# Two heads in one 32-row band of a weighed attention result, in a decoder layer on one core

### What does this kernel compute?

```python
# self-attention, after xn = layernorm(x) * gamma + beta
AC = jnp.einsum('bihd,bjhd->bhij', q + u, k)
BD = _relative_shift(jnp.einsum('bihd,jhd->bhij', q + v, p))
attn = jax.nn.softmax((AC + BD) / math.sqrt(d), axis=-1)      # 512 x 512 for each head
out = jnp.einsum('bhij,bjhd->bihd', attn, val).reshape(b, s, d) @ Wf + bf
# cross-attention
dots = jnp.einsum('bhnd,bhmd->bhnm', q, k) * SCALE
attn = jax.nn.softmax(dots, axis=-1)                          # 512 x 77 for each head
out = jnp.einsum('bhnm,bhmd->bhnd', attn, v).transpose(0, 2, 1, 3).reshape(b, n, DIM) @ wo.T + bo
```

### Which lines change?

The value block of an odd head holds its eight columns and its column of ones at columns 9 to 17 instead of 0 to 8. An even and an odd head are then accumulated into the same PSUM band: the even one starts the sum and the odd one adds to it, where the other's columns are zeros. `out_T`, `turn_out` and `norm` of self-attention run once for two heads, on twice the useful columns. In cross-attention a query tile's result takes 256 columns instead of 512, so the copy is half as wide, and two turns are made instead of four; the multiplication of `norm` is split into two. The value blocks are filled in two copies by GpSimd, one for the even heads and one for the odd, where self-attention had four and cross-attention one. The number of weighing matmuls is the same.

```diff
+def half_band(bands, a):
+    return bands.rearrange("p j (w a) c -> p j w a c", a=2)[:, :, :, a, (HD + 1) * a:BAND]
...
-                    for j in range(QB):
-                        pool.tensor_copy(vz[:, it % 2, j, :, 0:HD],
-                                         v_all[:, 4 * b + j, BAND * g:BAND * g + BAND]
-                                         .rearrange("p (r d) -> p r d", r=4)).then_inc(s_vz, 1)
+                    for a in range(2):
+                        pool.tensor_copy(half_band(vz[:, it % 2], a)[:, :, :, 0:HD],
+                                         v_all[:, 4 * b:4 * b + QB, BAND * g:BAND * g + BAND]
+                                         .rearrange("p j (w a d) -> p j w a d", w=2, a=2)[:, :, :, a, :]
+                                         ).then_inc(s_vz, 1)
...
-                def out_T(blk):
-                    v.wait_ge(s_pv, blk + 1)
-                    v.tensor_copy(oT[:, blk % 2, :], psO[:, 0:P]).then_inc(s_oT, 1)
+                def out_T(two):
+                    v.wait_ge(s_pv, 2 * two + 2)
+                    v.tensor_copy(oT[:, two % 2, :], psO[:, 0:P]).then_inc(s_oT, 1)
...
-                    v.wait_ge(s_trO, blk + 1)
-                    v.reciprocal(rinv[:, blk % 2, :].rearrange("p (r a) -> p r a", a=1),
-                                 n[:, :, HD:HD + 1]).then_inc(s_rinv, 1)
-                    v.wait_ge(s_rinv, blk + 1)
-                    v.tensor_tensor(attn[:, QB * b:QB * b + QB, lane:lane + HD], n[:, :, 0:HD],
-                                    rinv[:, blk % 2, :].rearrange("p (r a) -> p r a", a=1)
-                                    .to_broadcast([P, QB, HD]), ALU.mult).then_inc(s_norm, 1)
+                    inv = rinv[:, two % 2, :].rearrange("p (r a x) -> p r a x", r=4, x=1)
+                    v.wait_ge(s_trO, two + 1)
+                    v.reciprocal(inv, n[:, :, :, HD:HD + 1]).then_inc(s_rinv, 1)
+                    v.wait_ge(s_rinv, two + 1)
+                    v.tensor_tensor(attn[:, QB * b:QB * b + QB, lane:lane + 2 * HD]
+                                    .rearrange("p r (a d) -> p r a d", a=2), n[:, :, :, 0:HD],
+                                    inv.to_broadcast([P, QB, 2, HD]), ALU.mult).then_inc(s_norm, 1)
...
-                    if s >= 12 and s % 4 == 0 and (s - 12) // 4 < HEADS:
-                        norm((s - 12) // 4)
+                    if s >= 16 and s % 8 == 0 and (s - 16) // 8 < HEADS // 2:
+                        norm((s - 16) // 8)
...
-                    if s >= 10 and s % 4 == 2 and (s - 10) // 4 < HEADS:
-                        out_T((s - 10) // 4)
+                    if s >= 14 and s % 8 == 6 and (s - 14) // 8 < HEADS // 2:
+                        out_T((s - 14) // 8)
...
-                    if blk:
-                        pe.wait_ge(s_norm, blk)
+                    if blk >= 2:
+                        pe.wait_ge(s_norm, blk // 2)
...
-                                             probT[:, blk % 2, r, j, :], start=j == 0, stop=j == QB - 1)
+                                             probT[:, blk % 2, r, j, :], start=j == 0 and h % 2 == 0,
+                                             stop=j == QB - 1 and h % 2 == 1)
...
-                    if s >= 11 and s % 4 == 3 and (s - 11) // 4 < HEADS:
-                        turn_out((s - 11) // 4)
+                    if s >= 15 and s % 8 == 7 and (s - 15) // 8 < HEADS // 2:
+                        turn_out((s - 15) // 8)
...
# cross-attention
-                    act.activation(o2T[:, k % 2, :, :], psum[:, bankO, :].rearrange("p (g i) -> p g i", g=HG),
+                    act.activation(o2T[:, k % 2, :, :], psum[:, bankO, 0:2 * P].rearrange("p (g i) -> p g i", g=2),
                                    ACT.Copy).then_inc(s["oT"], 1)
...
-                    v.tensor_tensor(at2[:, bass.ds(T * b + k, 1), :].rearrange("p a (h d) -> p (a h) d", h=H),
-                                    n[:, :, 0:HD], rin[:, k % 2, :].rearrange("p (h a) -> p h a", a=1)
-                                    .to_broadcast([P, H, HD]), ALU.mult).then_inc(s["at2"], 1)
+                    for g in range(2):
+                        last = v.tensor_tensor(at2[:, bass.ds(T * b + k, 1), g * P // 2:(g + 1) * P // 2]
+                                               .rearrange("p x (a r d) -> p (x r) a d", a=2, r=4),
+                                               n[:, 4 * g:4 * g + 4, :, 0:HD],
+                                               inv[:, 4 * g:4 * g + 4, :, :].to_broadcast([P, 4, 2, HD]), ALU.mult)
+                        last.then_inc(s["at2"], 1)
...
-                            last = pe.matmul(psum[BAND * r:BAND * r + BAND, bankO, g * P:(g + 1) * P],
+                            last = pe.matmul(psum[BAND * r:BAND * r + BAND, bankO, h * P:(h + 1) * P],
                                              v2z[:, k % 2, 4 * g + r, :],
-                                             pT[:, u % 2, 4 * a + r, :], start=True, stop=True)
+                                             pT[:, u % 2, 4 * a + r, :], start=a == 0, stop=a == 1)
...
-                    for g in range(HG):
+                    for g in range(2):
                         last = pe.transpose(psum[:, bankN, g * P:(g + 1) * P], o2T[:, k % 2, g, :], ident[:])
```

More of the change, by code:

```diff
@@ L149, in self_attention @@
         oT = sb("oT", [P, 2, P])
-        rinv = sb("rinv", [P, 2, 4])
+        rinv = sb("rinv", [P, 2, 8])
         psA = [psum[:, k, :] for k in range(2)]
@@ L316, in _ @@
                 pool.wait_ge(zeroed, 1)
-                pool.memset(vz[:, :, :, :, HD:HD + 1], 1.0).then_inc(zeroed, 1)
+                for i in range(2):
+                    for a in range(2):
+                        pool.memset(half_band(vz[:, i], a)[:, :, :, HD:HD + 1], 1.0).then_inc(zeroed, 1)
                 pool.wait_ge(epsm, 1)
@@ L320, in _ @@
                 pool.wait_ge(kz_zero, 1)
-                pool.wait_ge(zeroed, 2)
+                pool.wait_ge(zeroed, 5)
                 pool.wait_ge(rs, 2)
@@ L470, in shift, with norm @@
                                     ALU.subtract).then_inc(s_sub_even, 1)
-                def out_T(blk):
-                    v.wait_ge(s_pv, blk + 1)
-                    v.tensor_copy(oT[:, blk % 2, :], psO[:, 0:P]).then_inc(s_oT, 1)
-                def norm(blk):
-                    it, k, h, r = place(QB * blk)
-                    b, lane = it // HG, BAND * (it % HG) + HD * h
-                    n = psO[:, P:2 * P].rearrange("p (r c) -> p r c", r=4)
-                    v.wait_ge(s_trO, blk + 1)
-                    v.reciprocal(rinv[:, blk % 2, :].rearrange("p (r a) -> p r a", a=1),
-                                 n[:, :, HD:HD + 1]).then_inc(s_rinv, 1)
-                    v.wait_ge(s_rinv, blk + 1)
-                    v.tensor_tensor(attn[:, QB * b:QB * b + QB, lane:lane + HD], n[:, :, 0:HD],
-                                    rinv[:, blk % 2, :].rearrange("p (r a) -> p r a", a=1)
-                                    .to_broadcast([P, QB, HD]), ALU.mult).then_inc(s_norm, 1)
+                def out_T(two):
+                    v.wait_ge(s_pv, 2 * two + 2)
+                    v.tensor_copy(oT[:, two % 2, :], psO[:, 0:P]).then_inc(s_oT, 1)
+                def norm(two):
+                    it, k, h, r = place(2 * QB * two)
+                    b, lane = it // HG, BAND * (it % HG) + HD * h
+                    n = psO[:, P:2 * P].rearrange("p (r c) -> p r c", r=4)[:, :, 0:2 * HD + 2].rearrange(
+                        "p r (a c) -> p r a c", a=2)
+                    inv = rinv[:, two % 2, :].rearrange("p (r a x) -> p r a x", r=4, x=1)
[5 more added lines that the diff above has]
+                                    inv.to_broadcast([P, QB, 2, HD]), ALU.mult).then_inc(s_norm, 1)
                 def first_stack(m):
@@ L631, in weigh @@
                         pe.wait_ge(ve, B)
-                    if blk:
-                        pe.wait_ge(s_norm, blk)
+                    if blk >= 2:
+                        pe.wait_ge(s_norm, blk // 2)
                     if k == 0:
-                        pe.wait_ge(zeroed, 2)
-                        pe.wait_ge(s_vz, 4 * it + 4)
+                        pe.wait_ge(zeroed, 5)
+                        pe.wait_ge(s_vz, 2 * it + 2)
                     for j in range(QB):
@@ L639, in weigh, with turn_out @@
                             last = pe.matmul(psO[BAND * r:BAND * r + BAND, 0:P], vz[:, it % 2, j, h, :],
-                                             probT[:, blk % 2, r, j, :], start=j == 0, stop=j == QB - 1)
+                                             probT[:, blk % 2, r, j, :], start=j == 0 and h % 2 == 0,
+                                             stop=j == QB - 1 and h % 2 == 1)
                     last.then_inc(s_pv, 1)
-                def turn_out(blk):
-                    pe.wait_ge(s_oT, blk + 1)
-                    pe.transpose(psO[:, P:2 * P], oT[:, blk % 2, :], ident[:]).then_inc(s_trO, 1)
+                def turn_out(two):
```

(31 more changed lines are left out.)

### What did one profiled run look like?

How to read it: one execution, slowest core, us unless ns; L and a number is a source line. 1 busy time by engine, 2 the same in 40 slices (tenths; PEclk the granted TensorE clock), 3 DMA queues, 4 the chain that set the end, 5 groups by cost and what they waited for, 6 DMA issues and landing times. The chain is left out here.

```text
span 735.0 us, 16467 instructions
## 1 busy us (share of the span) xinstructions
PE 677.4 (92%) x5692; PEld 504.4 (69%) x5692; DVE 569.0 (77%) x1431; ACT 570.8 (78%) x875; POOL 350.5 (48%) x357
## 2 busy tenths in 40 slices
PE   4889999999999999999999788999689999999993
PEld 1356666676666666666777646888668888888882
DVE  5666888878888788887888488887765777787877
ACT  3657888788887888878865488999468999999993
POOL 4537667786677766777688413224100321233300
PEclk9579999999999999999999999999869999999997
DMA  3899999999999999999992200000004121122101
GB/s 125 315 392 359 400 377 383 381 367 390 366 387 376 372 386 371 383 378 365 388 377 119 60 1 1 2 0 1 1 1 144 61 87 47 67 86 86 58 2 58
DMA packets 34435, 156.50 MB, mean 213 GB/s; under 512 B 5995, under 2 KB 12447, under 8 KB 16959
## 3 DMA queue, kind: packets, MB, share of 16 engines
q1 hardware_dynamic: 33503, 154.56, 55.7%
q10 hardware_dynamic: 864, 1.05, 0.5%
HBM read 83.04 MB, written 72.56 MB: 212 GB/s over the span
## 5 line engine op out<-in xcount | busy, mean ns | idle before, releaser
L299 POOL TENSOR_SCALAR neg<-neg,nmax 128x512 f32<-128x512 f32 x128 | 214.4, 1675 | 98.1 <-DVE nmax L463 95.0
L463 DVE CUSTOM_DVE_ANT_0 neg<-psum,bd 128x512 f32<-128x512 f32 x256 | 175.3, 688 | 64.9 <-PE psum L615 63.0
L362 ACT ACTIVATE staged<-psum 128x1024 f32<-128x1024 f32 x121 | 124.3, 1027 | 53.5 <-PE psum L601 51.9
L369 ACT ACTIVATE probT<-psum 128x512 f32<-128x512 f32 x256 | 150.6, 596 | 18.4 <-PE psum L623 16.1
L623 PE MATMUL psum<-ident,neg 128*128 128x128 f32 x1024 | 155.3, 274 | 3.1 <-POOL neg L299 1.8
L623 PEld LDWEIGHTS psum<-ident,neg 128*128 128x128 f32 x1024 | 126.6, 141 | 31.1 <-issue 8.9
L615 PE MATMUL psum<-ksz,qus 128*128 128x512 f32 x256 | 135.4, 529 | 0.0
L1508 DVE TENSOR_TENSOR hl<-hf,hh 128x512 fp32r<-128x512 f32 x128 | 93.7, 737 | 38.1 <-ACT hh L1457 35.3
L1453 ACT ACTIVATE hf<-psum,b 128x512 f32<-128x512 f32 x128 | 88.6, 692 | 12.4 <-PE psum L1604 5.5
L1457 ACT ACTIVATE hh<-psum,b 128x512 fp32r<-128x512 f32 x128 | 87.5, 683 | 0.0
L601 PE MATMUL psum<-pos,qvs 32*128 32x512 f32 x256 | 64.6, 509 | 15.7 <-issue 10.4
(11 more groups left out here) (169 smaller groups left out, 1133.1 us busy)
## 6 DMA issues: line engine op xcount, KB each, us to landing
bd_rows<-staged SPq DMA_DIRECT2D x64, 1026.0 KB, 5.6
bd<-bd_rows SPq DMA_DIRECT2D x64, 1024.0 KB, 8.9
share<-gate_rows SPq DMA_DIRECT2D x8, 1024.0 KB, 4.7
bd_rows<-staged SPq DMA_DIRECT2D x64, 64.1 KB, 5.8
w<-in_w SPq DMA_DIRECT2D x16, 256.0 KB, 3.0
out<-final SPq DMA_DIRECT2D x4, 256.0 KB, 2.2
wst<-in_wst SPq DMA_DIRECT2D x1, 520.0 KB, 7.0
xr<-in_x SPq DMA_DIRECT2D x2, 256.0 KB, 5.5
```

The lines of the kernel that those rows point to most:

```text
L299: pool.tensor_scalar(neg[:, n % NEGS, :], neg[:, n % NEGS, :], nmax[:, n % NEGS:n % NEGS + 1], None, ALU.subtract).then_inc(s_sub, 1)
L362: act.activation(staged[:, 2 * hp:2 * hp + 2, r, 1:ROW], psD, ACT.Copy).then_inc(s_row, 1)
L369: act.activation(probT[:, blk % 2, n % 4, :, :], psT[n % 2].rearrange("p (j i) -> p j i", j=QB), ACT.Exp, scale=-1.0).then_inc(s_exp, 1)
L463: v.tensor_tensor_reduce(neg[:, n % NEGS, :], psA[n % 2], bd[:, h % RING, n % QB, :], -SCALE, HUGE, ALU.add, ALU.min, nmax[:, n % NEGS:n % ...
```

### How long did it take before?

| What | Value |
|---|---|
| median of 3 runs | 735.62 us (lowest 734.42) |
| profiled execution | 736.8 us, its span 735.0 us |
| PE busy | 677.4 us (92%) |
| DVE, ACT busy | 569.0 us (77%), 570.8 us (78%) |
| POOL busy | 350.5 us (48%) |
| DMA, whole span | 156.50 MB, mean 213 GB/s |

### What was predicted before the run?

TensorE was taken to set the pace in both attentions, with the DMA engines close behind in self-attention. 5.5 us there plus 3.2 us in cross-attention made 8.7 us, 735.6 to about 727 us; range 724 to 732, at worst 739.

### Faster or slower?

New time over old: 0.988, so faster.

After the change the kernel takes 726.5 us, median of 4 runs (725.53 to 728.82), against 735.25 us before: 0.988 of the time, 95% interval 0.9849 to 0.991. Of the four executions before, one took 1585.87 us, more than twice the other three (734.42 to 735.62); without it the median before is 734.89 us and the difference 8.4 us. The profiled execution took 725.53 us, its span is 723.8 us.

What follows compares the result with a forecast made beforehand.

Steps and rivals of the forecast that it cites:

- 724 with everything given back: Whole kernel, low end of the range: all the time of the dropped turns is gained, none lost to the DMA engines.
- 732 with self-attention held by the DMA engines: Whole kernel, slower case: the reads of position scores set self-attention's pace; 732 us, no chance given.
- Self-attention was put at 5.5 us: Self-attention: gain taken as 5.5 us, from 8.3 us for dropped turns, part of which may return as a gap.
- cross-attention was put at 3.2 us: Cross-attention: two fewer turns give about 0.2 us per query tile; over 16 tiles 3.2 us.
- TensorE sets the pace, so VectorE's halved copies are off the path: Middle of self-attention: TensorE busy 174.95 of 180 us, VectorE mostly waits, so its halved copies and normalisations count for nothing.
- 32 turns of 0.26 us, 8.3 us: Self-attention: each dropped turn of a result held TensorE's order for 0.26 us; 32 over 64 heads give 8.3 us.
- The DMA engines, 0.99 busy, hold part of it back: Self-attention: at 379 GB/s and unchanged bytes, little room before reads of position scores set the pace; 5.5 us taken.
- ScalarE's narrower copy: Cross-attention: the copy of 0.598 us, half as wide, should free about 0.25 us, so ScalarE does not become the limit.
- room for a second multiplication: Cross-attention: VectorE's second multiplication adds perhaps 0.1 us to one of 0.292 us, and VectorE has the room.

### Why was the prediction right in its sum and wrong in three of its steps?

The main cause of the 8.75 us: turns of the result that leave TensorE's order, in both attentions, and one copy of VectorE per group of four heads that stood in front of work for which TensorE waits. The profiles before and after differ by 5.17 us in self-attention (from the third pair of heads to the last) and by 3.46 us in cross-attention. With the turns alone put back into the new kernel, self-attention lost 2.92 us and cross-attention 3.17 us; with the copies alone put back, 2.26 us and 0.13 us. Together that is 5.18 of the 5.17 us that self-attention had gained, and 3.30 of 3.46 us in cross-attention.

Two periods are named below. Self-attention works through its heads in pairs, and the pairs take two times in turn: 10.28 and 12.78 us before, 10.05 and 12.60 us after. Cross-attention goes by query tiles, of 4.25 us before and 4.03 us after.

**Forecast and outcome.** About 727 us was forecast, 724 with everything given back and 732 with self-attention held by the DMA engines; 726.5 us was measured, 0.988 of before (0.9849 to 0.991). Self-attention was put at 5.5 us and gained 5.17; cross-attention was put at 3.2 us and gained 3.46. The second was right by its reasons. The first was right by luck: it was 8.3 us for the turns, less 2.8 us for the DMA engines, and nothing for VectorE's copies, where the runs show 2.92 us for the turns, nothing for the DMA engines and 2.26 us for the copies.

**"TensorE sets the pace, so VectorE's halved copies are off the path": the first step that failed.** TensorE is busy for 97% of the middle of self-attention, and most of the time VectorE waits for it. But once in each group of four heads the order is the other way round: TensorE stands for 0.72 us until VectorE has made the stacked queries for the next position scores. VectorE's copy of a head's result came right before that stack and held it for 0.20 us. With the copies put back alone, the gap went from 0.74 to 0.93 us, the pairs of heads that hold it from 12.60 back to the 12.78 us of before, and the kernel took 729.88 us. The gap takes 0.72 us of a period of 23 us, which a share of 97% has room for, and it could be seen before, in the list of waits from 60 to 380 us (us in total, times, longest):

```profile
PE psum L601 <- issue: 9.4, 13, 0.7
```

L601 are the position scores. The list names no engine as the cause; in the code the position scores of a new group wait for the stack.

**"32 turns of 0.26 us, 8.3 us": the second step that failed.** The length was nearly right: from the turns of a unit to the position scores it is 0.75 us with the turn of the result and 0.53 without, so a turn holds 0.22 us. The count was wrong. Every second dropped turn stood in front of the 0.72 us gap and ran inside it for nothing. With all 32 put back, the pairs of heads without the gap went from 10.05 to 10.28 us, as before, and those with it stayed at 12.60 us: 2.92 us from the third pair on, not 8.3. What the start of TensorE's next instruction says about an instruction's price held only where no wait stood behind it.

**"The DMA engines, 0.99 busy, hold part of it back": the third step that failed.** This was to turn 8.3 us into 5.5. With half of the reads left out the DMA share fell from 1.00 to 0.79 and the pairs of heads still took 10.05 and 12.59 us. The Trainium skill, page "Perfetto Trace Analysis", section "Identifying the Most-Contended Engine", says that the occupancy of 16 DMA engines misleads, and that one should look at the HBM utilization instead. The first half agrees with this case: a share of 1.00 cost nothing. For the second half, the page's peak for a core's memory bandwidth, in its section "Engine Utilization", is 358 GB/s, and the 385 GB/s of this stage are 108% of it. In its section "Roofline" the same page of the Trainium skill calls more than 100% normal for a kernel on a single core and gives about 120% as its practical ceiling. By that the stage lay below its ceiling; the run with half of the reads, in which neither period changed by more than about 0.01 us, agrees. The list of waits of the kernel after shows five copies of ScalarE that waited for earlier writes, 5.3 us in all from 60 to 380 us; neither kernel's list names a transfer as what TensorE waits for.

**Cross-attention: right.** The forecast was that TensorE has no idle time there, so that each of the two dropped turns of a query tile gives its place back, 0.2 us a tile. TensorE is busy for 30.00 of 30 us; four turns held 0.41 us and two hold 0.20, and the tile went from 4.25 to 4.03 us. That ScalarE's narrower copy (0.598 to 0.383 us) is not what gains was shown by the wide copy put back: 4.03 us. That VectorE has room for a second multiplication was right: 27.20 of 30 us busy afterwards.

**The step that was missing.** The Trainium skill, page "Perfetto Trace Analysis", section "Optimization Strategy", says to find the gaps on the engine that one optimizes, and for each the semaphore it waits for and the instruction that will raise it. Done for TensorE before the change, that leads from the 0.72 us gap to the stack, and from the stack to the copy in front of it; the runs with the turns and with the copies put back agree (0.53 and 0.93 us of gap, against 0.74 us without either).

**What stays open.** Whole times do not add up as the stages do. With the turns alone put back the kernel took 735.64 us and with the copies alone 729.88 us, 9.1 and 3.4 us over the 726.5 us after, together 12.5 us where 8.75 had been gained. So the account rests on the stages, each read from one profile per kernel. With the turns put back about 3 us are not explained by the two attentions; its profile has 2.6 us more between them, at a granted clock of 0.90 against 1.00, and the kernel with half of the reads left out, which has none of these turns, shows 2.7 us more there. The start of the program took 2.18 us less in the profile after than in that before, with a mean TensorE clock of 0.92 against 0.70 from 15 to 60 us; no run shows that the change has to do with it.

### What carries over to other kernels?

Price a dropped instruction by its place: here it was free in front of a wait, and in front of work that the pacing engine waited for, an instruction on an engine that mostly waits counted in full. An engine that is 97% busy can still wait for others in the remaining 3%, so follow its gaps to the code's own semaphores, also those that the profile calls "issue". Where a loop is periodic, compare its periods one by one; two alternating periods told apart here what a sum over the stage had mixed.

### What did the runs show of the hardware?

The DMA engines carried 385 GB/s at a share of 1.00 without slowing the loop, and taking a quarter of that traffic away changed neither period by more than about 0.01 us. So the share of busy DMA time did not tell whether there is room. The times of the reads fit better: a read of 1 MB took a median of 10.0 us from issue to landing in the kernel after, and in the middle of self-attention VectorE first used its bytes 14 to 20 us after the issue.

ScalarE ran at 39.48 of 40 us busy with the wide copy and the query tile still took 4.03 us, so here a second engine was near its limit beside the one that set the pace, at a cost of 0.13 us over the whole stage.
